# Block-factor table for the weight mixing, and a re-ordered attention step with the second tokens one step later

**Profiler page.** The page is one execution under the profiler, slowest core; times in us unless marked ns, Lnnn a source line. Parts: engine busy times, 40 slices in busy tenths (PEclk is TensorE's granted clock), DMA queues, the critical chain, the costliest instruction groups (busy, mean ns, idle before and its releaser), DMA issues.

```text
span 208.2 us, 4009 instructions
## 1 busy us (share of the span) xinstructions
PE 188.5 (91%) x1301; PEld 135.3 (65%) x1301; DVE 142.2 (68%) x384; ACT 116.4 (56%) x366; POOL 104.4 (50%) x187
## 2 busy tenths in 40 slices
PE   7988967999899999999999898869889999999874
PEld 5745634566566656665666566548568998989774
DVE  3777061578877977797778676854488688587762
ACT  2556255368766966786687579875862322232100
POOL 7668162557777787768743947764232104003300
PEclk9999597699999999999999999999999999999999
DMA  5275101011011101110100000000000002020021
GB/s 159 77 205 134 15 2 19 0 20 24 1 21 19 19 6 19 19 20 2 19 3 0 5 3 0 0 0 3 0 0 3 2 2 76 0 79 0 0 94 57
DMA packets 6502, 5.86 MB, mean 28 GB/s; under 512 B 841, under 2 KB 6105, under 8 KB 6482
## 3 DMA queue, kind: packets, MB, share of 16 engines
q1 hardware_dynamic: 4194, 3.65, 5.9%
q0 software_dynamic: 1920, 1.57, 5.1%
q10 hardware_dynamic: 368, 0.39, 0.7%
HBM read 4.03 MB, written 1.57 MB: 27 GB/s over the span
## 4 chain that ended last, share of the span: by engine, by line
PE 44%; ACT 16%; POOL 15%; DVE 13%; issue 10%; POOLq 0%; DVEq 0%; ACTq 0%
POOL rstd L342 8%; PE ps_qkv L843 7%; PE ps_s L970 6%; PE ps_x L843 4%; PE ps_s L792 4%; ACT x L541 4%; PE ps_qkv L861 3%; POOL ve L340 3%; PE ps_s L972 3%; ACT p L468 3%; DVE oT L646 2%; ACT v_sb L487 2%; PE ps_pv L970 2%; POOL nbias L402 2%; ACT x2T L497 2%
## 5 line engine op out<-in xcount | busy, mean ns | idle before, releaser
L468 ACT ACTIVATE p<-ps_s,nmax 128x128 f32<-128x128 f32 x96 | 33.9, 380 | 0.0
L342 POOL TENSOR_TENSOR rstd<-ve,half_neg 128x1 f32<-128x1 f32 x48 | 28.4, 592 | 3.9 <-POOL ve L340 0.2
L610 DVE SCALAR_TENSOR_TENSOR cos_part<-ps_qkv,rstd,rope_sb 128x384 f32<-128x384 f32 x16 | 9.9, 617 | 25.9 <-PE ps_qkv L865 25.9
L417 POOL TENSOR_TENSOR H<-H,b 128x768 f32<-128x768 f32 x4 | 8.0, 2010 | 37.0 <-PE ps_pv L972 37.0
L329 POOL DMA_INDIRECT H<-in_tok_table,ids_seg_sb x16 | 24.2, 1512 | 4.4 <-issue 2.8
L367 POOL TENSOR_TENSOR qk<-cos_part,sin_part 128x384 f32<-128x384 f32 x16 | 16.0, 999 | 20.3 <-DVE sin_part L612 20.3
L970 PE MATMUL ps_s<-w_parts,hT_hi 128*128 128x384 f32 x72 | 21.9, 357 | 2.2 <-DVE hT_lo L741 1.3
L861 PE MATMUL ps_qkv<-wqkv,x1T 128*128 128x288 f32 x64 | 20.6, 448 | 2.2 <-ACT coef_b L463 1.4
L541 ACT ACTIVATE x<-H,nbias,rstd 128x192 f32<-128x192 f32 x16 | 8.8, 547 | 23.8 <-POOL nbias L402 23.8
L741 DVE TENSOR_TENSOR hT_lo<-h_act,hT_hi 128x512 fp32r<-128x512 f32 x24 | 21.2, 882 | 0.8
L468 ACT ACTIVATION_READ_ACCUMULATOR p<-ps_s,nmax 128x1 f32 x96 | 21.0, 219 | 0.0
(11 more groups left out here) (134 smaller groups left out, 446.4 us busy)
## 6 DMA issues: line engine op xcount, KB each, us to landing
out<-H SPq DMA_DIRECT2D x3, 384.0 KB, 2.6
w<-in_w_proj SPq DMA_DIRECT2D x1, 576.0 KB
rows_sb<-in_rows_in SPq DMA_DIRECT2D x2, 192.0 KB, 4.2
w<-in_w_fc SPq DMA_DIRECT2D x1, 384.0 KB
w<-in_w_fc SPq DMA_DIRECT2D x2, 192.0 KB
out<-H SPq DMA_DIRECT2D x4, 96.0 KB, 1.6
H<-in_tok_table,ids_seg_sb POOLq DMA_INDIRECT x16, 3.6
proj_sb<-in_qkv_low_rank ACTq DMA_DIRECT2D x2, 108.0 KB, 3.3
```

The lines of the kernel that those rows point to most:

```text
L342: pool.tensor_tensor(rstd[k][b % 2][:, :], ve[k][:, :], half_neg[:, :], ALU.pow)\
L468: e = act.activation(p[:, h * T:(h + 1) * T], s_bank[h // 2][:, (h % 2) * T:(h % 2 + 1) * T], ACT.Exp, bias=nmax[:, h:h + 1], accum_out=rs ...
```

**Old kernel.**

| | before |
|---|---|
| median of 3 runs | 210.47 us (209.82 to 210.82) |
| profiled execution: time, span | 210.03 us, 208.2 us |
| TensorE busy | 188.5 us (91% of the span) |
| VectorE, ScalarE, GpSimd busy | 142.2, 116.4, 104.4 us |
| granted TensorE clock, 17 to 25 us and 33 to 41 us | 0.68 and 0.57 of full speed |
| granted TensorE clock, 41 to 190 us | 1.00 |
| TensorE busy in 131 to 140, 140 to 150, 150 to 170 us | 7.22, 8.53, 19.43 us |
| start of the projections of tokens 14 and 15 | 122.58 and 130.08 us |
| matmuls of one hidden chunk (5) | 1.17 us |
| eight matmuls of the first coefficient tiles | 15.24 to 18.1 us |

**Reference program.**

```python
h = _L0_tok_ref(x, mask, tok_table, seg_table, pos_table, gamma, beta)       # gather, add, layer norm
h = h + _L0_attn_ref(_layernorm(h), qA, qB, kA, kB, vA, vB, o_w)             # 6 heads of 32, rank 48, softmax over 128
h = h + _L0_ffn_ref(_layernorm(h), w_fc, b_fc, w_proj, b_proj, alpha_e, alpha_r)

# in _L0_ffn_ref, with E_MAX = 192, H_MAX = 768
for i, e in enumerate([96, 144, 192]):
    m_in = (d_idx < e)
    for j, r in enumerate([2, 3, 4]):
        a = alpha_e[i] * alpha_r[j]
        m_out = (h_idx < r * e)
        C0 += a * (m_out[:, None] * m_in[None, :]);  c0b += a * m_out
        C1 += a * (m_in[:, None] * m_out[None, :]);  c1b += a * m_in
h = new_gelu(x @ (w_fc * C0).T + b_fc * c0b)
out = h @ (w_proj * C1).T + b_proj * c1b
```

**Modification.** The coefficients are no longer expanded by matmuls to full size. Nine small matmuls (`factors`) build a table with one factor for each block of 48 columns, one copy of ScalarE takes it out of PSUM, and the multiply into the weights broadcasts each factor over its 48 columns, in steps 10 to 16. The split of the mixing rows into high and low parts falls away. Second normalisation (NORM2) and the transposes behind it (TOKENS2) come one step later, the transposes of the probabilities (PROBS) and the copy of them move from the end of step b+1 into step b+2, and the order of the stages within a step is new on TensorE, ScalarE, VectorE and, for one part, GpSimd. The hidden chunks of the last steps are placed anew.

```diff
-AGGR0 = -3
+AGGR0 = -2
 NORM0 = -2
 STAT1 = -2
 AGGR1 = -1
 TOKENS = -1
 PROJ = 0
 SCORE = 1
+PROBS = 2
 VALUES = 2
 OUT = 2
-NORM2 = 2
-TOKENS2 = 3
+NORM2 = 3
+TOKENS2 = 4
 FIRST, LAST = EMBED, B - 1 + TOKENS2
 N0 = 4
-NCOEF = N0 + HC + 1
+NMIX = N0 + HC + 1
+UNIT = math.gcd(*EMBEDS, *(r * e for e in EMBEDS for r in RATIOS))
+UH, UD = HID // UNIT, D // UNIT
+TAB1, TABB, TABLE = 2 * UH, 2 * UH + HC * (UD + 1), 2 * UH + HC * (UD + 1) + UD
 AHEAD = 4
 WARM = 2 * T
-WARM_START, WARM_FOLD, WARM_COEF = 26, 4, 1
-COEF_INSIDE = {0: range(0, 4)}
-COEF_STEPS = {0: range(4, 9), 1: range(9, NCOEF)}
+WARM_START, WARM_FOLD, WARM_PROJ = 26, 4, 12
 PREFILL = {TOKENS - 1: 0, TOKENS: 1, TOKENS + 2: 2}
-SPLIT_STEPS = {12: range(0, 1), 13: range(1, 3), 14: range(3, 6), 15: range(6, 9), 16: range(9, NCOEF)}
+SPLIT_STEPS = {10: range(0, 1), 11: range(1, 2), 12: range(2, 3), 13: range(3, 5), 14: range(5, 7), 15: range(7, 9), 16: range(9, 11)}
 DRAIN = B + SCORE
-HID_PE = {"values": {DRAIN - 1: range(0, 1)}, "probs": {DRAIN - 1: range(1, 2)},
-          "behind": {DRAIN - 1: range(2, 3), DRAIN: range(3, HC)}}
-HID_ACT = {"inverse": {DRAIN: range(0, 3)}, "behind": {DRAIN: range(3, HC)}}
-HID_DVE = {DRAIN: range(0, HC - 2), DRAIN + 1: range(HC - 2, HC)}
+HID_PE = {"values": {DRAIN - 1: [0], DRAIN: [3]}, "probs": {DRAIN - 1: [1], DRAIN: [4]}, "turned": {DRAIN: [2]},
+          "behind": {DRAIN + 1: [5]}}
+HID_ACT = {"first": {DRAIN: [0]}, "inverse": {DRAIN: [1, 2], DRAIN + 1: [4]}, "behind": {DRAIN: [3], DRAIN + 2: [5]}}
+HID_DVE = {"first": {DRAIN: [0]}, "second": {DRAIN: [1]}, "behind": {DRAIN: [2], DRAIN + 1: [3], DRAIN + 2: [4, 5]}}
...
+                if t > 1 and is_row(t, AGGR0):
+                    b = t - AGGR0
+                    inv_std(0, b)
                 if is_row(t, AGGR1):
                     b = t - AGGR1
                     if b >= 2:
                         pool.wait_ge(v_done, b - 1)
                     inv_std(1, b)
-                if is_row(t, AGGR0):
-                    b = t - AGGR0
+                if t <= 0 and is_row(t, STAT0):
+                    b = t - STAT0
                     inv_std(0, b)
                 if is_row(t, SCORE):
...
-            def coefficients_out(n):
-                act.wait_ge(coef_ps, n + 1)
-                if n < N0:
-                    dst, first, w = coef0[:, chunk0(n // 2, n % 2)], 0, HID // 2
-                elif n < N0 + HC:
-                    dst, first, w = coef1[:, (n - N0) * (D + 1):(n - N0 + 1) * (D + 1)], 1, D + 1
-                else:
-                    dst, first, w = coef_b[:, :], 0, D
-                act.copy(dst, ps_c[n % 2][:, first:first + w]).then_inc(coef_done, 1)
...
+                for m in HID_ACT["first"].get(t, ()):
+                    gelu(0, m)
+                if t == SCORE:
+                    act.wait_ge(table_ps, 1)
+                    act.copy(table[:, :], ps_ow[:, 0:TABLE]).then_inc(table_done, 1)
+                if is_row(t, SCORE):
+                    b = t - SCORE
+                    act.wait_ge(qkT_ps, b + 1)
+                    if b >= 1:
+                        act.wait_ge(s_ps, b)
+                    act.copy(qkT[:, :], ps_x[0:KH, 0:4 * T]).then_inc(qkT_done, 1)
+                if is_row(t, PROBS):
+                    b = t - PROBS
+                    act.wait_ge(pT_ps, b + 1)
+                    if b >= 1:
+                        act.wait_ge(pv_ps, b)
+                    act.copy(pT[:, :].rearrange("p (j n) -> p j n", j=HPB), s_all).then_inc(pT_done, 1)
...
+                dve.tensor_scalar(mix_unit[:, 1:UD + 1], m_in_sb[:, 0:D:UNIT], alphas[:, 0:1], alphas[:, 1:2],
+                                  ALU.mult, ALU.mult).then_inc(mix_done, 1)
+                dve.tensor_tensor(mix_unit[:, 0:1], alphas[:, 0:1], alphas[:, 1:2], ALU.mult).then_inc(mix_done, 1)
+            def mix_weights(n):
+                dve.wait_ge(ffn_in, 6 * 16)
+                dve.wait_ge(table_done, 1)
+                units = lambda x: x.rearrange("p (u w) -> p u w", w=UNIT)
+                factor = lambda a, n: table[:, a:a + n].unsqueeze(2).to_broadcast([128, n, UNIT])
+                if n < N0:
+                    w = units(w0[:, chunk0(n // 2, n % 2)])
+                    dve.tensor_tensor(w, w, factor(n * UH // 2, UH // 2), ALU.mult).then_inc(mixed, 1)
+                elif n < N0 + HC:
+                    m = n - N0
+                    w, a = units(w1[:, m * D:(m + 1) * D]), TAB1 + m * (UD + 1)
+                    dve.tensor_tensor(b0[:, m:m + 1], bfc_sb[:, m:m + 1], table[:, a:a + 1], ALU.mult)
+                    dve.tensor_tensor(w, w, factor(a + 1, UD), ALU.mult).then_inc(mixed, 1)
+                else:
+                    dve.tensor_tensor(units(b1[:, :]), units(bproj_sb), factor(TABB, UD), ALU.mult).then_inc(mixed, 1)
...
-            def coefficients(n):
-                if n >= 2:
-                    pe.wait_ge(coef_done, n - 1)
-                else:
-                    pe.wait_ge(mix_hi, 3)
-                    pe.wait_ge(mix_lo, 1)
-                dst = ps_c[n % 2]
-                for i, part in enumerate(("hi", "lo")):
-                    x, ends = mix_part[part], dict(start=(i == 0), stop=(i == 1))
-                    if n < N0:
-                        k, half = n // 2, n % 2
-                        mm = pe.matmul(dst[:, 0:HID // 2], x[:, 2 + k * 128:2 + (k + 1) * 128],
-                                       m_out_r[:, half * HID // 2:(half + 1) * HID // 2], **ends)
-                    elif n < N0 + HC:
-                        m = n - N0
-                        mm = pe.matmul(dst[:, 0:D + 2], m_out_r[:, m * 128:(m + 1) * 128],
-                                       x[:, 0:2 + D], **ends)
-                    else:
-                        mm = pe.matmul(dst[:, 0:D], ones_r[:, :], x[:, 2:2 + D], **ends)
-                mm.then_inc(coef_ps, 1)
+            def factors():
+                pe.wait_ge(mix_done, 4)
+                out = lambda a, n: ps_ow[:, a:a + n]
+                ends = dict(start=True, stop=True, skip_group_check=True)
+                for k in range(2):
+                    pe.matmul(out(k * UH, UH), mix[:, k * 128:(k + 1) * 128], m_out_sb[:, 0:HID:UNIT], **ends)
+                for m in range(HC):
+                    pe.matmul(out(TAB1 + m * (UD + 1), UD + 1), m_out_sb[:, m * 128:(m + 1) * 128], mix_unit[:, :], **ends)
+                pe.matmul(out(TABB, UD), ones9[:, :], mix_unit[:, 1:UD + 1], **ends).then_inc(table_ps, 1)
...
+                if is_row(t, PROBS):
+                    b = t - PROBS
+                    for h in range(HEADS):
+                        if h in (0, 4):
+                            pe.wait_ge(p_done, 2 * b + 1 + h // 4)
+                        mm = pe.transpose(s_bank[h // 2][:, (h % 2) * T:(h % 2 + 1) * T],
+                                          p[:, h * T:(h + 1) * T], ident[:, :])
+                    mm.then_inc(pT_ps, 1)
+                for m in HID_PE["turned"].get(t, ()):
+                    hidden(0, m, m)
+                if is_row(t, PROJ):
                     for i in range(2):
                         rows, k = slice(64 * i, 64 * (i + 1)), 2 - i
                         mm = pe.matmul(qkv[:, i * QKV:(i + 1) * QKV], x1T[rows, k * T:(k + 1) * T],
                                        wqkv[rows, 3 * D + i * QKV:3 * D + (i + 1) * QKV],
                                        start=False, stop=True, skip_group_check=True)
                     mm.then_inc(qkv_ps, 2)
...
-                for n in COEF_INSIDE.get(t, ()):
-                    coefficients(n)
-                    keep_busy(WARM_COEF)
+                if t == PROJ:
+                    factors()
+                    keep_busy(WARM_PROJ)
+                if is_row(t, TOKENS2):
+                    b = t - TOKENS2
+                    pe.wait_ge(x2_norm, b + 1)
+                    pe.wait_ge(h1_done, min(b + 2, B))
+                    if b == B - 1:
+                        pe.wait_ge(x2_done, b)
+                    for k in range(2):
+                        mm = pe.transpose(ps_ow[:, k * T:(k + 1) * T], x2[:, k * 64:k * 64 + 128], ident[:, :])
+                    mm.then_inc(x2T_ps, 1)
...
-                    if b >= 1:
-                        pe.wait_ge(x2_done, b)
+                    if b >= 2:
+                        pe.wait_ge(x2_done, b - 1)
+                    elif b == 1:
+                        pe.wait_ge(h1_done, 1)
...
```

More of the change, by code:

```diff
@@ L14 @@
+import math
 import concourse.bass as bass
@@ L116, in lm_layer @@
         alphas = mixing_sb[:, 2 * D + HID:]
-        MW = 2 + D + 64
+        MW = D + 64
         mix = sb("mix", [NC9, MW])
-        mix_part = {"hi": sb("mix_hi", [NC9, MW], f32r), "lo": sb("mix_lo", [NC9, MW], f32r)}
-        m_out_r = sb("m_out_r", [NC9, HID], f32r)
+        mix_unit = sb("mix_unit", [NC9, UD + 1])
         ones9 = sb("ones9", [NC9, T])
[L122 to L125, removed]
+        table = sb("table", [128, TABLE])
```

(151 more changed lines are left out.)

54 lines of the change are left out of this document (removed).

**Predicted.** The prediction took long early steps with coefficient matmuls and a low clock to bound the attention part's start, and TensorE its settled step. It summed 210.5 - 6 - 2.5 - 1 + 1 = 202 us, range 197 to 207.

**Outcome.** New time over old: 0.923, so faster.

The changed kernel takes 194.48 us (median of 4 runs, 192.93 to 196.22) against 210.14 us: 15.7 us less, ratio 0.923 with a 95% interval of 0.914 to 0.932. The forecast was 202 us with a range of 197 to 207. The profiled execution of after is the slowest of its four (196.22 us, span 194.4, mean granted clock 0.991); in the two fastest, 192.93 and 193.37 us, the clock was 1.000 throughout, so its trace holds a dip of the clock that they lack.

What follows compares the result with a forecast made beforehand.

Steps and rivals of the forecast that it cites:

- the four terms of the forecast sum: Whole kernel: first three steps 6 us less, settled steps 2.5 less, weight mixing 1 less, drain 1 more.
- the start's term: First three steps: coefficient matmuls out, table and fillers in, long chains broken; 6 us less together, part by the clock.
- The clock's share: First three steps: part of the 6 us gain was to come by the clock; no separate size given.
- the long chains: Early steps: moving the probabilities' transposes and second normalisation a step later breaks exposed chains; within the 6 us.
- The settled step: Ten settled steps: only the 0.32 us oT wait can go, TensorE's work stays; about 0.25 us each, 2.5 us.
- The weight mixing: Mixing steps: spreading the weight mixing over seven steps gives back 1 us; such a step took 7.5 us before.
- The drain: End of the attention part: one step more, with hidden matmuls as filler; 1 us more.
- The rival: ScalarE: a wait behind the softmax closes a ring longer than 7.11 us; 0.4 us in 14 steps, 212 us; slower 0.06.

**Why the prediction was wrong.**

The direction was right; the size was not: 202 us was forecast and 194.48 measured, below the range of 197 to 207. By the trace of after the four terms of the forecast sum came to 14.0 us less instead of 8.5, and the start's term holds 4.1 of the 5.5 us between them. That trace is the slowest of four executions; the median is 15.7 us below.

**The step that failed is the term for the start.** The forecast took 6 us off the first three steps, as about 6 us of coefficient matmuls out, 3 us of table and fillers in, and the rest by the clock and the new order. The trace of after shows 10.1 us (30.2 to 20.1 us), and that execution still had a dip of the clock that cost 1.7 us. With the fillers left out, and no dip in that trace, the three steps took 17.6 us, 12.6 us less than before. The sum behind the 6 us was loose at both ends. The 6 us of matmuls counted two stretches of 2.9 us: the first has four fillers in it, the second ran at half clock, and four more matmuls at 31.86 us were not counted. The table and the 12 fillers (matmuls of no use, issued to keep TensorE busy) held TensorE for 3.4 us at full clock (14.96 to 18.38 us with the table put alone into the old kernel), not 3.

**The main cause of the 15.7 us** is that 22 matmuls over nine rows, which expanded the coefficients, left the start of the kernel. With the small table in their place and everything else as in the kernel before, the time was 200.69 us, 9.3 us less. These matmuls cost by their own time, and by bringing TensorE from 2.4 to 1.2 GHz for the steps behind them. With 22 such matmuls put back beside the table, unread and with no copy behind them, the kernel took 210.60 us against 210.48 for the kernel before, and its first three steps 29.7 instead of 20.6 us: the matmuls alone are enough for the whole loss at the start. That does not make ScalarE's eleven copies free. The forecast named the last of them as holding token 2's projection, and it did: TensorE waited 1.45 us for it in the kernel before and 1.64 us with the matmuls padded to 128 rows, and with the table it does not wait there. The other 5.6 us are the new order and the later stages (204.39 us with the order alone, and the coefficient matmuls kept).

**The clock's share.** The forecast had the clock as a part of the 6 us and gave it no size. The same matmuls padded to 128 rows, with the same columns, places and copies, left the clock at 1.00 in the first three steps of the trace, which took 25.1 instead of 30.2 us: 5.1 us by the clock. The step from 25.1 to the 20.6 us of the table alone, 4.5 us, is the matmuls' own time with their copies and waits, the 1.64 us wait among them. The whole padded kernel took 205.87 us against 210.48. The clock's price could have been read ahead from the profile of before: granted clocks of 0.84, 0.81 and 0.68 over 9.7, 11.0 and 9.7 us are 6.7 us lost, and TensorE was busy for 8.92, 7.55 and 9.62 us of those steps, so most of it was on the path. The matmuls that the forecast itself quoted, 2.29 us at the low clock against 0.97 us later, say the same (0.97 is their part of the chain; in the timeline the four take 1.14 us, half of 2.29).

**The new order in the start** was worth 2.1 us in step 1: 7.2 us with the table alone, 5.1 us in the new order with the fillers left out, at the same full clock. There the old order waited 1.3 us in TensorE's queue for the exponentials before the transposes of the probabilities, as the forecast had said of the long chains. Step 2 gave 0.2 us of it back (7.1 to 7.3 us).

**The settled step** was forecast right in size, 0.25 us in ten steps, and measured 0.23 (71.2 to 68.9 us). The reason given was only half right. The forecast said that the 0.32 us wait for VectorE's multiply ahead of the output projection (oT) would go and that TensorE's own work would stay. The wait did go, but TensorE now waits 0.46 us (3.7 us in 8 steps) for ScalarE's copy of v ahead of the transposes of the next token. What pays for it is TensorE's busy time, which fell from 15.37 to 14.74 of 16 us. Part of this lies in two transpose pairs, those of the second normalised row and of the inverse sums: by the starts in the timeline they hold the queue for 0.28 and 0.22 us instead of 0.40 each. They stand next to each other in both kernels, in turned order, so why they became shorter is not shown. The chain of waits now runs through GpSimd: rope sum, gather of a token, inverse deviation. Once the gathers end, the step falls from 6.90 to 6.76 us. No run varied the order on GpSimd alone, so that it sets the 6.90 us is read from the chain and not shown by an experiment.

**The weight mixing** was forecast at 1 us. The two steps 13 and 14 went from 15.3 to 13.5 us, 1.8 us less. Before, they were 1.1 us longer than two settled steps (14.2 us), and this is what the mixing gave back; the other 0.7 us is the shorter step.

**The drain** was forecast at 1 us more for the step that the later second normalisation adds. From the projection of token 15 to the end it took 78.3 us against 78.1: the hidden matmuls cover the added step.

**The rival** that was named, a longer ring behind the softmax on ScalarE, did not come; the new order alone gained 5.6 us (204.39 us). Its price does not come out of its own numbers: 0.4 us in 14 steps is 5.6 us, which on 202 us gives 207.6 and not 212, unless most of the start's gain is lost besides, by a low clock that the forecast gave no number.

**What to carry to other kernels.**

Where the profile shows a granted clock below 1.00 in a stretch in which TensorE is busy, price it first: one minus the clock, times the length, is the most that is to be had. Here it gave 6.7 us, and 5.1 us came, half of the largest term. Matmuls over few rows, in long stretches, can be dear out of proportion to their own duration, so build small tables on TensorE in few columns, and expand by a broadcast read on another engine. Waits that look like the cause of a low clock should be tested by padding or filling before the order is changed for them. And read the clock of the whole span: a fall near the end can stand in the same total as the effect at the start.

**What the runs showed of the hardware.**

In the first three steps TensorE's clock fell in or behind stretches of matmuls over nine rows, even where TensorE was not idle. In the kernel before, TensorE was at 1.2 GHz from about 19.8 us, behind the first stretch of such matmuls and just ahead of the second, and again from about 33.5 us, behind four more of them and inside a wait of 1.45 us. With 40 fillers put into the waits of that kernel, its trace had no second fall, and the first came at 21.6 us, right behind the second stretch; so the wait had a part in the second fall. With 22 such matmuls beside the table, unread, the clock fell at about 17.4 us, after 5 us in which TensorE was busy without a gap, the last 3 of them mostly with nine-row matmuls. With the operands padded to 128 rows the traced execution stayed at 2.4 GHz, although TensorE waited 0.86 us in step 0 and 1.64 us at the end of step 1, and was busy for only 60% of step 1. The other three executions of the padded kernel had a mean clock of 0.975 to 0.992 over the span, against 0.935 to 0.965 in the kernel before beside them, and no trace.

Rows are not all that counts, and the fall is not the same in each execution. In the trace of after the clock falls at about 17.3 us, at the end of the table's own nine-row matmuls, and the 12 fillers behind them take 2.67 us; the same table had no fall behind it in the traces of the table alone and of the kernel without fillers, nor in two of the four executions of after. Near the end of two traces (the one with 40 fillers and the one with the unread matmuls) the clock was at 1.2 GHz for about 3.4 us from about the end of a wait of 1.28 or 1.29 us, with matmuls over 128 rows before and behind it. The kernel before waited 1.27 us at the same place and kept 2.4 GHz. Why one execution falls there and another does not is not shown.

The Trainium skill, in "TensorE: Matmul & The Clock Gate", Part 1, has the two levels, 1.2 and 2.4 GHz, and lets the gate choose by how busy TensorE has been recently. The trace agrees on the levels, with the same four projection matmuls at 2.29 and 1.14 us, and the falls near the end, behind waits, fit its choice by activity. In the first steps it does not agree if busy is read from the profile's busy time: at 12.06 of 12.10 us busy the clock was 0.71, and at 5.68 of 9.40 us it was 1.00. The measurement decides here: the rows that a matmul fills counted.
